# Attention's order of work by pairs, and the front without empty products

### Which function is being tuned?

```python
x = x + L0_attn(layernorm(x))    # W_in, conv, recurrence over 512 tokens, 32 heads
x = x + L0_ffn(layernorm(x))
x = x + L1_attn(layernorm(x))
x = x + L1_ffn(layernorm(x))
# L1_attn: 16 heads of 64
x = rmsnorm(tokens, norm_w)
q, (k, v) = x @ Wq, split(x @ Wkv)
sim = q @ k.T * 64 ** -0.5, causal
out = sigmoid(x @ Wg) * (softmax(sim) @ v)
return out @ Wout
```

### What was edited?

The front's 14 empty products go, and the last stage's empty products write to another bank. In attention, both scores of a pair stand together; keys and queries of pairs 0 and 1 are made before the loop and later ones two pairs ahead; the values' sums move from the keys' bank 6 to the second half of bank 2, beside the short tile's first scores; the value chunks, the exponentials, the copies and the output products are put in an order to match.

```diff
-        for _ in range(FIRST_WARM):
-            pe.matmul(GATE[1][:, 0:P], k.ident[:], k.ident[:])
...
-                pe.matmul(k.bank[6][:, 0:P], k.ident[:], k.ident[:])
+                pe.matmul(k.bank[2][:, FW:FW + P], k.ident[:], k.ident[:])
...
-    TR, OB, PJ, O = (k.bank[4], k.bank[5]), k.bank[6], k.bank[7], (k.bank[2], k.bank[7])
+    TR, KB, PJ, O = (k.bank[4], k.bank[5]), k.bank[6], k.bank[7], (k.bank[6], k.bank[7])
+    VO = k.bank[2][:, ROWS:]
...  TensorE
+        project_k(1)
+        project_q(1)
         for g in range(PAIRS):
             scores(g, LONG)
+            scores(g, 0)
+            if g == 0:
+                pe.wait_ge(s["v_taken"], EARLY)
+                value_chunk(EARLY, TR[0])
+                pe.wait_ge(s["gate"], 1)
+                value_chunk(EARLY + 1, TR[1])
+            elif g <= 2:
+                pe.wait_ge(s["q_taken"], g + 2)
+                value_chunk(EARLY + 1 + g, PJ)
             if g >= 2:
                 values(g - 2)
...
             if g > 0:
                 turn(g - 1, LONG)
-            if 2 <= g < PAIRS - 1:
-                project_q(g + 1)
-            if g + 1 < PAIRS:
...
-                project_k(g + 1)
...
-            scores(g, 0)
...
+            if g + 2 < PAIRS:
+                project_k(g + 2)
+                if 0 < g <= 2:
+                    pe.wait_ge(s["v_taken"], EARLY + 2 + g)
+                project_q(g + 2)
             if g == PAIRS - 1:
-                for c in range(PAIRS - 2):
-                    add_pair(1, c)
+                for c in range(PAIRS - 3):
+                    for sl in (1, 0):
+                        add_pair(sl, c)
             if g > 0:
                 turn(g - 1, 0)
+        for sl in (1, 0):
+            add_pair(sl, PAIRS - 3)
         turn(PAIRS - 1, LONG)
         values(PAIRS - 2)
         turn(PAIRS - 1, 0)
-        pe.wait_ge(s["exped"], 2 * UN)
-        for c in range(PAIRS - 2):
-            add_pair(0, c)
...  VectorE
         take_q(0)
+        take_q(1)
         for g in range(PAIRS + 2):
             if g < PAIRS:
                 hide(g, LONG)
...
-            if 0 < g <= PAIRS:
-                invert(g - 1, 0)
             if 2 <= g != PAIRS:
                 take_values(g - 2)
+            if g < PAIRS:
+                hide(g, 0)
+                maximum(g, 0)
             if 0 < g <= PAIRS:
                 copy_turned(g - 1, LONG)
...
-            if 0 < g < PAIRS:
+            if g < PAIRS:
                 invert(g, LONG)
-            if g + 1 < PAIRS:
-                take_q(g + 1)
-            if g < PAIRS:
-                hide(g, 0)
-                maximum(g, 0)
...
+            if g + 2 < PAIRS:
+                take_q(g + 2)
             if 0 < g <= PAIRS:
                 copy_turned(g - 1, 0)
+            if g < PAIRS:
+                invert(g, 0)
```

More of the change, by code:

```diff
@@ L42 @@
 WARM = 9
-FIRST_WARM = 14
 AHEAD = 1
@@ L1400, in project_k @@
         def project_k(g):
-            pe.matmul(OB[:], wkv[:, g * P:(g + 1) * P], xT[:]).then_inc(s["k_ready"], 1)
+            pe.wait_ge(s["k_taken"], g)
+            pe.matmul(KB[:], wkv[:, g * P:(g + 1) * P], xT[:]).then_inc(s["k_ready"], 1)
         def first_keys(h):
-            mm = pe.matmul(OB[:, h * FW:(h + 1) * FW], wkv[:, 0:P], xT[:, h * FW:(h + 1) * FW])
+            mm = pe.matmul(KB[:, h * FW:(h + 1) * FW], wkv[:, 0:P], xT[:, h * FW:(h + 1) * FW])
             if h == 1:
@@ L1409, in project_q @@
         def project_q(g):
+            if g > 0:
+                pe.wait_ge(s["q_taken"], g)
             pe.matmul(PJ[:, 0:ROWS], wq[:, g * P:(g + 1) * P], xq[:]).then_inc(s["q_ready"], 1)
@@ L1423, in scores @@
             else:
-                pe.wait_ge(s["v_taken"], 1 if sl == LONG else EARLY)
+                pe.wait_ge(s["v_taken"], 1 if sl == LONG else EARLY - 1)
             for h in range(2):
@@ L1432, in turn @@
             n = unit(g, sl)
+            if n == 0:
+                pe.wait_ge(s["v_taken"], EARLY + 2)
             for h in range(2):
@@ L1443, in values @@
             pe.wait_ge(s["v_taken"], EARLY + (2 if g < PAIRS // 2 else 4))
-            pe.wait_ge(s["k_taken"], min(g + 3, PAIRS))
             if g > 0:
@@ L1453, in values @@
                     c0 = (2 * g + h) * DHEAD
-                    mm = pe.matmul(OB[64 * h:64 * h + 64, first:ROWS], v[:, j, c0:c0 + DHEAD], prT[:, g % 2, h, j, first:],
+                    mm = pe.matmul(VO[64 * h:64 * h + 64, first:ROWS], v[:, j, c0:c0 + DHEAD], prT[:, g % 2, h, j, first:],
                                    start=(j == 0), stop=(j == TILES - 1))
@@ L1496, in _ @@
         mm.then_inc(s["g_ready"], 1)
+        project_k(1)
+        project_q(1)
         for g in range(PAIRS):
             scores(g, LONG)
+            scores(g, 0)
[7 more added lines that the diff above has]
+                value_chunk(EARLY + 1 + g, PJ)
             if g >= 2:
                 values(g - 2)
[L1501 to L1504, removed]
             if g > 0:
                 turn(g - 1, LONG)
-            if 2 <= g < PAIRS - 1:
-                project_q(g + 1)
-            if g + 1 < PAIRS:
-                pe.wait_ge(s["k_taken"], g + 1)
-                if g >= 2:
-                    pe.wait_ge(s["taken"], g - 1)
-                project_k(g + 1)
[L1515 to L1521, removed]
-            scores(g, 0)
-            if g == 0:
-                pe.wait_ge(s["gate"], 1)
-                value_chunk(EARLY + 2, TR[1])
+            if g + 2 < PAIRS:
[3 more added lines that the diff above has]
+                project_q(g + 2)
             if g == PAIRS - 1:
-                for c in range(PAIRS - 2):
-                    add_pair(1, c)
+                for c in range(PAIRS - 3):
+                    for sl in (1, 0):
+                        add_pair(sl, c)
             if g > 0:
                 turn(g - 1, 0)
+        for sl in (1, 0):
+            add_pair(sl, PAIRS - 3)
         turn(PAIRS - 1, LONG)
@@ L1568, in take_k @@
             act.wait_ge(s["k_ready"], g + 1)
-            act.copy(kT[:, g % 2], OB[:]).then_inc(s["k_taken"], 1)
+            act.copy(kT[:, g % 2], KB[:]).then_inc(s["k_taken"], 1)
         def take_v(j, bank):
@@ L1597, in _ @@
         act.activation(sg[:].rearrange("p s h -> p (s h)"), GT[:, 0:SLOTS * HEADS], ACT.Exp, scale=-1.0).then_inc(s["gate"], 1)
+        take_k(1)
         for g in range(PAIRS + 1):
-            if 1 < g < PAIRS:
+            if g == 0:
+                take_v(EARLY, TR[0])
+                take_v(EARLY + 1, TR[1])
+            if g < PAIRS:
                 exponentials(g, LONG)
[L1601 to L1604, removed]
+            if 0 < g <= 2:
+                take_v(EARLY + 1 + g, PJ)
             if g > 0:
                 copy_turned(g - 1, LONG)
-            if g + 1 < PAIRS:
[L1608 to L1612, removed]
+            if g + 2 < PAIRS:
+                take_k(g + 2)
+            if g < PAIRS:
+                exponentials(g, 0)
             if g > 0:
                 copy_turned(g - 1, 0)
-            if g < PAIRS:
-                exponentials(g, 0)
     @block.vector
@@ L1656, in take_values @@
             dve.wait_ge(s["pv_ready"], g + 1)
-            dve.tensor_copy(attT[:, g], OB[:, 0:ROWS]).then_inc(s["taken"], 1)
+            dve.tensor_copy(attT[:, g], VO).then_inc(s["taken"], 1)
         def turn_rows(h):
@@ L1704, in _ @@
                 take_values(g - 2)
-            if 0 < g < PAIRS:
+            if g < PAIRS:
                 invert(g, LONG)
-            if g + 1 < PAIRS:
-                take_q(g + 1)
-            if g < PAIRS:
-                hide(g, 0)
-                maximum(g, 0)
-            if g == 0:
-                invert(g, LONG)
+            if g + 2 < PAIRS:
+                take_q(g + 2)
             if 0 < g <= PAIRS:
                 copy_turned(g - 1, 0)
+            if g < PAIRS:
+                invert(g, 0)
             if g == 0:
```

### What does the profiler show before the change?

One profiled execution on the slowest core, in us unless ns is written; L12 is line 12 of the kernel. 1 busy time (PEld: TensorE's weight loads), 2 busy tenths in 40 slices (PEclk: granted clock), 3 DMA queues, 4 the chain that ended last, 5 costly groups with the idle time before them and its releaser, 6 DMA issues.

```text
span 321.4 us, 5615 instructions; the slowest of 8 cores (303.7 to 321.4 us)
## 1 busy us (share of the span) xinstructions
PE 299.9 (93%) x1853; PEld 189.1 (59%) x1853; DVE 213.8 (67%) x674; ACT 174.9 (54%) x351; POOL 152.5 (47%) x217
## 2 busy tenths in 40 slices
PE   7789999999999979989799999999998999999994
PEld 7443333334444556667577768889644655577883
DVE  3599987979677969999989442202558877864200
ACT  2685555667656595555345653624756566643421
POOL 1393666557973568897897730000005345350000
PEclk9968888888888888888668999999999999999999
DMA  3792321404866747468997003900000000000000
GB/s 78 227 314 117 149 97 70 197 33 146 286 173 184 195 107 191 111 186 210 315 261 243 4 2 75 310 3 2 1 0 0 2 0 2 0 4 0 2 0 16
DMA packets 27187, 34.64 MB, mean 108 GB/s; under 512 B 2581, under 2 KB 22549, under 8 KB 25621
## 3 DMA queue, kind: packets, MB, share of 16 engines
q1 hardware_dynamic: 26886, 34.15, 35.1%
q10 hardware_dynamic: 272, 0.13, 0.1%
HBM read 25.68 MB, written 8.60 MB: 107 GB/s over the span
## 4 chain that ended last, share of the span: by engine, by line
PE 39%; POOL 10%; DVE 6%; issue 5%; ACT 1%; POOLq 0%; DVEq 0%; ACTq 0%
PE banks L1252 13%; PE banks L1454 4%; POOL det L1082 4%; PE banks L1226 3%; PE banks L1438 3%; PE banks L1428 2%; PE banks L763 2%; PE banks L1278 2%; POOL early L1083 2%; POOL early L1063 2%; POOL wide L1083 2%; PE banks L1401 2%; DVE banks L1630 2%; PE banks L728 1%; PE banks L1460 1%
## 5 line engine op out<-in xcount | busy, mean ns | idle before, releaser
L248 PE MATMUL banks<-wide,valueT 128*128 128x512 f32 x128 | 72.0, 714 | 0.0
L1737 POOL TENSOR_SCALAR pr<-pr,rs,sg 128x512 f32<-128x512 f32 (+1 forms) x32 | 21.0, 667 | 72.3 <-DVE rs L1645 72.3
L248 PEld LDWEIGHTS banks<-wide,valueT 128*128 128x128 f32 x128 | 27.9, 225 | 39.8 <-issue 39.8
L972 DVE TENSOR_TENSOR det<-banks,ring 128x1024 f32<-128x1024 f32 x32 | 38.5, 1217 | 7.0 <-POOL wide L1083 5.2
L636 POOL TENSOR_TENSOR spare<-spare 128x512 f32<-128x512 f32 (+3 forms) x40 | 27.4, 686 | 22.6 <-ACT spare L268 20.2
L394 DVE SCALAR_TENSOR_TENSOR banks<-ring,beta,banks 128x64 f32<-128x64 f32 x128 | 35.6, 278 | 0.0
L852 ACT COPY early<-banks 128x512 f32<-128x512 f32 x32 | 18.8, 589 | 30.3 <-PE banks L731 30.3
L391 DVE TENSOR_TENSOR banks<-banks,bc 128x64 f32<-128x64 f32 x128 | 28.9, 226 | 6.2 <-ACT ring L238 6.0
L1082 POOL TENSOR_TENSOR det<-det 128x256 f32<-128x256 f32 x32 | 23.4, 732 | 13.2 <-DVE det L972 10.2
L1252 PE MATMUL banks<-bc 128*128 128x256 f32 x128 | 28.6, 380 | 0.0
L397 DVE TENSOR_TENSOR ring<-ring,banks 128x64 f32<-128x64 f32 x128 | 27.3, 213 | 0.0
(11 more groups left out here) (226 smaller groups left out, 576.2 us busy)
## 6 DMA issues: line engine op xcount, KB each, us to landing
ring<-psi SPq DMA_DIRECT2D x15, 768.0 KB, 7.7
psi<-ring SPq DMA_DIRECT2D x7, 1024.0 KB, 3.9
wide<-in_w_bc SPq DMA_DIRECT2D x4, 1024.0 KB, 12.0
bc<-in_f_h SPq DMA_DIRECT2D x2, 1024.0 KB, 11.5
wide<-in_f_h SPq DMA_DIRECT2D x2, 1024.0 KB, 9.9
psi<-ring SPq DMA_DIRECT2D x2, 512.0 KB, 3.5
bc<-in_wkv SPq DMA_DIRECT2D x1, 1024.0 KB, 10.2
bc<-in_f_w SPq DMA_DIRECT2D x3, 256.0 KB, 7.0
```

Source lines behind the costliest of these rows:

```text
L248: mm = pe.matmul(k.bank[6 - g % 2 * 2 + u][:], m["valueT"][:, c, t * P:(t + 1) * P], w_bc[:, c, o:o + 4 * HN], start=(c == 0), stop=(c == 1))
L972: dve.tensor_tensor(pp[:, q % 2].rearrange("p (i b k c n) -> p i b k c n", b=2, k=2, c=2, n=N), sc.unsqueeze(4).broadcast_to([P, G4, 2, 2, ...
L1737: pool.tensor_scalar(row, row, rs[:, g % 2, sl, h:h + 1], sg[:, sl, hd:hd + 1], ALU.mult, ALU.mult).then_inc(s["scaled"], 1)
```

### What were the times without the change?

| what | before |
|---|---|
| time, median of three runs | 307.36 us |
| span of the profiled execution, slowest core (core 0) | 321.4 us |
| spans of cores 0, 1, 4, 5 | 321.4, 320.5, 320.6, 319.7 us |
| spans of cores 2, 3, 6, 7 | 303.9, 304.7, 304.9, 303.7 us |
| granted TensorE clock, core 0 / core 3 | 0.897 / 1.000 |
| TensorE busy, core 0 | 299.9 us (93%) |
| VectorE busy, core 0 | 213.8 us (67%) |
| ScalarE busy, core 0 | 174.9 us (54%) |
| GpSimd busy, core 0 | 152.5 us (47%) |

### Faster or slower?

The kernel now needs 0.61% more time.

The changed kernel took 309.66 us (median of five runs, 309.43 to 310.05) against 307.42 us for the kernel before (five runs). The ratio of the two is 1.0061, with a 95% interval of 1.0035 to 1.0087: slower by about 1.9 us by this ratio (the medians lie 2.2 us apart). In a second set of runs it came out the same, 1.0061 (1.0036 to 1.0086).

What follows compares the result with a forecast made beforehand. The prediction took the chain releasing VectorE's recurrence to bound the front and a nearly always busy TensorE to bound attention: 307.36 + 1.2 (front) - 0.9 (attention) = 307.66, so 307.7 us, range 305.6 to 309.1 us.

Steps and rivals of the forecast that it cites:

- The front: Before VectorE's recurrence: without the 14 empties the real products run slowly, starting the recurrence, and so the end, 1.2 us later.
- The loop over pairs: Attention's five pairs: 0.12 us of TensorE's 0.30 us idle time won in each, 0.6 us in all.
- The copy before the short turn: Attention: VectorE copies the turned probabilities after both scores and a 1.23 us reduction; the short turn waits, limiting the win.
- the 0.39 us wait: Attention, TensorE's idle time before the last pair's end: counted as won, 0.39 us.
- The first two pairs: Attention's start: keys and queries made ahead delay the first scores, 0.1 us lost.

### Why was the prediction right in direction and wrong in size?

**The outcome and its cause.** The change made the kernel slower by 0.61% (interval 0.35% to 0.87%), about 1.9 us of 307.4 us; 307.66 us was forecast, within 305.6 to 309.1 us, and 309.66 us was measured. The main cause is TensorE's clock in attention: a new idle stretch of 2.0 us in the second pair (pair 1) let it fall from 2.4 to 1.2 GHz on five of eight cores, the slowest among them, which costs these 1.6 us. The second is the front: without the empties TensorE's first products ran at half speed, and the recurrence starts 1.3 us later in the mean of the cores. With empty products put into both places and all else of the change kept, the kernel took 307.04 us beside 309.48 us for the whole change on the same chip, and 307.25 us for the kernel before.

**The front: right about the slow start and in size, the size by luck.** The prediction read from the empties, which took 0.208 us a row against 0.12 us in the last stage, that they spent TensorE's slow start, and put 1.2 us on their removal. The value projection took 3.73 us instead of 1.94 us, and the way from the normalised rows to the recurrence grew from 12.0 to 13.3 us. With the empties taken out of the kernel before and nothing else changed, it was slower by 0.34% (0.17% to 0.52%), 1.1 us. But the prediction also said that the empties lie in idle time, so that their removal frees nothing, and that was wrong. In the kernel before they held the transposes back: these started 0.9 to 2.4 us behind the normalised rows (1.7 us on core 3), and 0.5 us behind them on every core without the empties. From the transposes to the tap product it takes 5.8 us instead of 3.5 us. So the slow products cost 2.3 us, about twice the estimate, and 1.1 us in the mean comes back; 1.2 us met the difference by luck. Fewer empties, ending before the rows arrive, were not tried.

That TensorE starts slow and that work releases it is also what the Trainium skill says, in "TensorE: Matmul & The Clock Gate", section "What's actually happening". The runs agree, with 3.3 to 3.7 us for four rows that take 1.94 us behind empties.

**The loop over pairs: right in direction, four times too small.** The prediction held that only TensorE's idle time can be won in attention, 3.3 us at most, and gave each of five rounds 0.12 us of its 0.30 us, as VectorE's copy would hold back the short turn. A round went from 6.42 to 5.90 us, 0.52 us: all 0.30 us of idle time, and the rest from the scores' products, which take 1.56 us back to back where they took 1.13 and 0.70 us apart. So work could be won as well as idle time: on a core with an undisturbed clock TensorE's idle time in attention grew from 3.85 to 4.84 us, and attention still took 0.2 us less. The copy before the short turn held TensorE in the last of the five rounds alone, where no keys or queries are left to fill the time. There the wait was 1.20 us, and it was for ScalarE's copy, which stands behind that pair's long exponentials. Behind these rounds the new order won 1.0 us (12.95 to 11.97 us), part of it the 0.39 us wait that the prediction counted as won.

**The first two pairs: the step that failed.** "I estimate 0.1 us lost there." On a core with an undisturbed clock the first values' sum came 22.0 us after the first keys instead of 18.6 us, 3.4 us later. Half of that is work moved ahead, which the rounds and the end won back; the other half is idle time, 3.1 us in three waits instead of 1.42 us in one. So attention as a whole took 63.46 us instead of 63.62 us: 0.2 us won where 0.9 us was forecast. The longest of the waits, 2.0 us, was in the orders of the two engines to be read: the queries of pair 3 share a bank with a value chunk whose copy stands behind pair 1's exponentials, and those stand behind the residual rows on VectorE. With two copies moved ahead of that pair's exponentials and of the short mask, attention took 62.6 us on every core, and the kernel was faster than before, 0.9978 (0.9965 to 0.9992), even without the front's empties.

**The clock in attention: not in the sum at all.** The prediction priced every TensorE row of attention at the speed of the kernel before, whose clock was 1.00 there on every core and whose longest idle stretch in attention was 1.42 us. With 2.0 us the clock fell to half for some 3.4 us on five cores. The eight score rows behind took 2.77 us instead of 1.56 us, and attention 65.0 to 65.1 us instead of 63.5 us. With eight empty products in the stretch, and no copy any earlier, all eight cores took 63.4 to 63.5 us. Over all traces the clock fell behind the unfilled wait on 16 of 24 cores and behind the filled one on none of 16. Whether TensorE would run at full speed had been asked of the front; it wasn't asked of the new order.

**The sum.** The front's mean and the slow cores' attention add to 1.3 + 1.4 = 2.7 us, but 1.9 us was measured. Such sums came out too high elsewhere too. With the stretch in pair 1 filled they give 1.0 us over the kernel before, and 0.3 us was measured (-0.3 to 0.8). With the two copies moved they give 0.2 us, and the kernel was 0.7 us faster. One reason is in the traces: the time is the slowest core's, and before the change the fronts of the cores ranged from 11.2 to 12.7 us, so the mean of 12.0 us is too low a base for the slowest. That this is the whole difference isn't shown.

**Left open.** What the front's empties are worth in the changed kernel isn't settled. In the kernel before they gave 1.1 us. Put back alone into the changed kernel, on a chip where the whole change wasn't run, they brought the front back to 12.3 us but left the ratio at 1.0064 (1.0032 to 1.0096). Beside the filled stretch the ratio is 0.9991 (0.9968 to 1.0014) with them and 1.0008 (0.9992 to 1.0024) without, on two chips. So the part of the 1.9 us that the front bears lies between nothing and about 1 us. Why some cores kept their clock behind the same 2.0 us wait isn't settled either. The move of the values' sums to the short scores' bank was not tried alone; the middle rounds' 5.90 us without idle time leave it no visible cost there.

### What carries over to other kernels?

Before new idle time on TensorE is priced at its own length, ask what its clock does behind it: here 2.0 us of waiting cost 1.6 us more in the products that followed on some cores, and nothing more on the cores beside them. When a pipeline is made deeper, walk its first two rounds engine by engine; the steady loop won 0.5 us a round, while a copy behind the wrong exponentials in its second round held TensorE for 2.0 us and, on most cores, cost it its clock. Empty products can pay where real ones on the critical chain follow a pause, as in both places here, but look at when they end: in front they ran on past the arrival of the rows and held the real products back by up to 1.9 us.

### What did the runs show of the hardware?

The granted clock's column does not show the slow start. Windows of the kernel after, core 3, in front (start and end, length; busy time of TensorE, weight loads, VectorE, ScalarE, GpSimd, each with its instructions; then the granted clock, the DMA share and GB/s):

```profile
0.00:8.00 8.00, 1.18 (x5) 0.79 (x5) 2.81 (x16) 2.28 (x4) 1.48 (x10) 1.00 0.37 87
8.00:12.00 4.00, 4.00 (x11) 2.83 (x12) 0.59 (x2) 0.99 (x5) 2.15 (x2) 1.00 0.88 276
```

The clock reads 1.00 while the projection's rows take twice their time; in attention the same loss reads 0.56 and 0.59. The column takes a stretch without a clock record for full speed: this core's first record in the trace, of full speed, begins at 13.6 us, and at 7.5 us in the kernel before. Up to there only the durations tell.

The same 2.01 us wait halved the clock on five of eight cores in two traces of the whole change, not the same five, and on six of eight with the front's empties back. Where empties cut the wait to 0.23 us, or reordered copies left 0.83 us as the longest wait of the first pairs, no core's attention was stretched. Two shorter waits, 0.83 and 0.27 us, stand in the 5 us before the 2.01 us in all these traces, so the runs show that these waits together can lower the clock, not what one of them does alone. The wait of 1.20 us later in attention never lowered the clock, nor did the 1.42 us of the kernel before.
